# Turn between the token steps and the expert tiles: the tile plan in steps 47 to 49, the first rows normalised by ScalarE, the first products among the last outputs

## The diff under test

- The expert of each full tile and its place in the list are planned from the counts after 44 steps, by VectorE, between other work of steps 47 to 49. The number of full tiles goes from 44 to 39, that of pairs from 8 to 13; pairs stand at every third tile from tile 14 on, instead of every sixth. The early choice of one expert for the first six tiles is gone, and GpSimd plans only the halves.
- ScalarE normalises the rows of tiles 0 and 1. TensorE turns tile 0 and makes the high parts of its first two products between the last outputs; ten products of zeros stand between the outputs of the step before.
- The gating of the last step runs in pieces inside VectorE's tiles 0 to 2; its exponential is made by GpSimd as a power of e.
- The exact Gelu is written over the PSUM tile that it reads, and VectorE takes the low part from there; TensorE waits for the low part before it writes this PSUM tile again.
- Fillers at the ends of the lists are written at tile 3. Conversions of the weights sit in other slots of the step loop. GpSimd waits for the store of tile k-1 in the middle of tile k, instead of for that of k-2 at its end.

```diff
+FILL = 10
-EARLY = V
-NF = (NTOK - E * (TILE - 1) + TILE - 1) // TILE
+LOOK = 44
+SEEN = B * (1 + TQ * LOOK)
+NF = (SEEN - E * (TILE - 1) + TILE - 1) // TILE
...
-PAIR_V = 2
+PAIR_R = V // 2
+PAIR_V = (2, 5)
...
# SyncE: the first loads, now for three tiles by the plan
-            sp.wait_ge(early_ready, 1)
+            sp.wait_ge(plan_ready, 1)
             sp.wait_ge(w_low, E)
             sp.wait_ge(h_summed, NQ)
...
-                sp.wait_ge(listed[q], 16 * TQ * (NQ // U - (0 if q <= 2 else 1)) + (16 if q == U - 1 else 0))
+                sp.wait_ge(listed[q], 16 * TQ * ((LOOK - 1 - q) // U + 1) + (16 if q == U - 1 else 0))
+            for k in range(3):
+                load_rows(k, 0, TJ, start_of(k, 0))
+                if k < 2:
+                    load_weights(k, weights_of(k, 0)).then_inc(w_tile_landed[k], 16)
...
# TensorE
+                if isinstance(m, int) and m == NQ + 1:
+                    outputs(m, q, [0])
+                    for _ in range(FILL):
+                        pe.matmul(ps_ht[:, 0:128], zeros[:], zeros[:], start=True, stop=True)
+                    outputs(m, q, [1])
+                elif isinstance(m, int) and m == NQ + 2:
+                    turn(0, 0)
+                    outputs(m, q, [0])
+                    open_first()
+                    outputs(m, q, [1])
...
+            def open_first():
+
+                pe.wait_ge(w_tile_landed[0], 16)
+                pe.wait_ge(xth_ready, 1)
+                for c in range(2):
+                    for part in range(2):
+                        pe.matmul(ps_g[c], w_t[:, 0, part, c, :], xn_t[:, 0, :], start=(part == 0), stop=False)
+
+            def close_first():
+
+                pe.wait_ge(xtl_ready, 1)
+                for c in range(2):
+                    pe.matmul(ps_g[c], w_t[:, 0, 0, c, :], xn_t[:, 1, :], start=False, stop=True).then_inc(up_ready, 1)
...
# first_layer
-                    wait(pe, gelu_done, k * FC + (c + 1 - FC))
+                    wait(pe, low_done, k * FC + (c + 1 - FC))
...
-            turn(0, 0)
-            begin(0, 0, 0)
+            for m in range(NQ + 1, NQ + 3):
+                step(m, (m - 1) % U)
+            close_first()
             for_tiles(pe, tile)
...
# ScalarE
+            def normalise(k, v):
+
+                act.wait_ge(tile_landed[v], 16)
+                wait(act, xt_ready, k)
+                for j in range(TJ):
+                    last = act.activation(xn[:, j, :], lt[:, v, j, 0:HID], ACT.Identity, bias=lt[:, v, j, HID + 1:HID + 2],
+                                          scale=lt[:, v, j, HID:HID + 1])
+                last.then_inc(xn_ready, 1)
...
-                    act.activation(hidden[:, 0, c, :], ps_g[c][:], ACT.Gelu).then_inc(high_done, 1)
-                    act.activation(full[c], ps_g[c][:], ACT.Gelu).then_inc(gelu_done, 1)
+                    act.activation(hidden[:, 0, c, :], ps_g[c], ACT.Gelu).then_inc(high_done, 1)
+                    act.activation(ps_g[c], ps_g[c], ACT.Gelu).then_inc(gelu_done, 1)
...
+            step(NQ + 1, NQ % U)
+            normalise(0, 0)
             turned_high(0, 0)
-            step(NQ + 3, (NQ + 2) % U)
+            normalise(1, 1)
+            step(NQ + 2, (NQ + 1) % U)
             act.activation(warm[:], zeros[:, 0:1], ACT.Gelu)
             for_tiles(act, tile)
...
# VectorE: the plan among the steps, the last step's gating among the tiles
+                elif m == LOOK + 4:
+                    step(m, q, plan_passed)
+                elif m == LOOK + 5:
+                    step(m, q, plan_tiles)
                 else:
                     step(m, q)
...
+                if m == LOOK + 3:
+                    plan_counts()
...
-                dve.tensor_tensor(hidden[:, 1, c, :], full[c], hidden[:, 0, c, :].bitcast(F32), ALU.subtract).then_inc(low_done, 1)
+                dve.tensor_tensor(hidden[:, 1, c, :], ps_g[c], hidden[:, 0, c, :].bitcast(F32), ALU.subtract).then_inc(low_done, 1)
...
                 if combines:
                     combine(k - 1, pv)
+                if fixed and k == 0:
+                    last_moments()
+                    last_top()
                 low(k, v, 1)
+                if fixed and k == 0:
+                    last_choice()
+                if fixed and k == 1:
+                    last_shift()
                 low(k, v, 2)
...
+                if fixed and k == 0:
+                    last_places()
                 if prepares:
                     normalise(k + 2, v2, g2, range(1, TJ))
-
+                if fixed and k == 2:
+                    last_gates()
+
+            last_stats()
             for_tiles(dve, tile)
...
# GpSimd
+                if isinstance(m, int) and m == NQ + 3:
+                    pool.wait_ge(last_scaled, 1)
+                    tt(expd[:], euler[:], scaled[:], ALU.pow).then_inc(last_exp, 1)
...
-                if not (fixed and k < 2):
-
-                    pool.wait_ge(stored[(v - 2) % V], (g if v < 2 else g + 1) * (16 * TJ))
-                    pool.sem_inc(results_left, 1)
+                    if j == 1 and not (fixed and k == 0):
+
+                        pool.wait_ge(stored[(v - 1) % V], (g if v < 1 else g + 1) * (16 * TJ))
+                        pool.sem_inc(results_left, 1)
...
-            plan_full()
-            for_tiles(pool, store_tile)
+            def store(k, v, g):
+                if not (isinstance(k, int) and k == 0):
+                    store_tile(k, v, g)
+
+            store_tile(0, 0, 0)
+            step(LAST, (LAST - 1) % U)
+            for_tiles(pool, store)
```

More of the change, by code:

```diff
@@ L314, in paired, with between, pairs_upto @@
         def paired(k, v):
[L316 to L326, removed]
+            return v in PAIR_V and not (isinstance(k, int) and k < PAIR_FROM)
+        def between(table):
+            return table[:, 0, PAIR_FROM + 1:NT + 2].rearrange("o (i r) -> o i r", r=PAIR_R)[:, :, 0:PAIR_R - 1]
+        def pairs_upto(v, g):
+            return 2 * g - (3 if v == PAIR_V[0] else 2)
         def rows_landed(k, v, g):
-            if v == PAIR_V and not (isinstance(k, int) and k < PAIR_FROM):
+            if v in PAIR_V and not (isinstance(k, int) and k < V):
                 return g * 32
-            return g * 16 + (32 if isinstance(k, int) and k == NT - 1 else 16)
+            return g * 16 + 16
         def for_tiles(eng, step):
@@ new lines, in _, with fill @@
+            for k in range(3):
+                load_rows(k, 0, TJ, start_of(k, 0))
+                if k < 2:
+                    load_weights(k, weights_of(k, 0)).then_inc(w_tile_landed[k], 16)
+            def fill():
+                sp.wait_ge(ends_ready, 1)
+                for e in range(E):
+                    end = sp.value_load(base_i[0:1, e:e + 1], min_val=e * REGION, max_val=e * REGION + NTOK)
+                    sp.dma_start(lists[bass.ds(end, TILE), :].rearrange("(j p) c -> p j c", p=128), filler[:])\
+                        .then_inc(filled, 16)
+                sp.dma_start(lists[E * REGION:E * REGION + TILE, :].rearrange("(j p) c -> p j c", p=128), filler[:])\
@@ L441, in _ @@
                     .then_inc(filled, 16)
-            sp.dma_start(lists[E * REGION:E * REGION + TILE, :].rearrange("(j p) c -> p j c", p=128), filler[:])\
-                .then_inc(filled, 16)
             def load_tile(k, v, g):
                 fixed = isinstance(k, int)
-                if fixed and k == EARLY - 3:
-                    sp.wait_ge(plan_ready, 1)
+                if fixed and k == 3:
+                    fill()
+                if fixed and k == PAIR_FROM - 3:
+                    sp.wait_ge(halves_ready, 1)
@@ L467, in load_tile @@
                         load_rows(vr, 0, TJ, start)
-                if not (fixed and (k + 2 < EARLY or k + 2 >= NT)):
+                if not (fixed and k + 2 >= NT):
                     vw = (v + 2) % V
@@ L471, in load_tile @@
                     wait(sp, down_done, k * FC)
[L472 to L479, removed]
+                    load_weights(vw % 3, w_from).then_inc(w_tile_landed[vw], 16)
+                    if paired(k + 2, vw):
+                        load_weights(3, weights_of(k + 2, 1)).then_inc(pair_landed, 16)
             for_tiles(sp, load_tile)
@@ L727, in begin @@
             def begin(k, v, g):
[L729 to L736, removed]
+                pe.wait_ge(w_tile_landed[v], g * 16 + 16)
+                if paired(k, v):
+                    pe.wait_ge(pair_landed, pairs_upto(v, g) * 16)
                 pe.wait_ge(xth_ready, k + 1)
@@ L758, in tile @@
                 for c in range(FC):
+                    if fixed and k == 0 and c == 2:
+                        ranks(NQ + 3)
                     pe.wait_ge(high_done, k * FC + (c + 1))
@@ L867, in _ @@
                     step(first + (q + 1), q)
-                    if q == 4:
+                    if q == 1:
                         w1_high_part(i)
-                    if q == 5:
+                    if q == 2:
```

(139 more changed lines are left out.)

165 lines of the change are left out of this document (64 added, 101 removed).

## The program it belongs to

```python
h = tok(x, W, b, token, pos)              # 128 images, 197 tokens each, 128 wide
h = h + s5(_layernorm(h), ...)            # a linear recurrence over the 197 tokens
h = h + ffn(_layernorm(h), ...)

def ffn(x, w_gating, gamma, w1, w2):      # 6 experts, 128 -> 512 -> 128
    probs = softmax(x @ w_gating)
    gate1, idx1 = max(probs), argmax(probs)
    gate1 = gate1 / (gate1 + second_largest(probs) + 1e-9)
    # each token goes to its expert idx1 alone; the capacity holds all tokens
    xn = rms_style_layernorm(x) * gamma
    return gate1 * (gelu(xn @ w1[idx1]) @ w2[idx1])
```

## The kernel as it stood

| what | value |
|---|---|
| time, median of 3 runs | 836.68 us (836.42 to 842.56) |
| the profiled execution's own time | 837.63 us |
| its span | 835.8 us |
| TensorE (PE) busy | 812.0 us, 97% |
| VectorE (DVE) busy | 676.1 us, 81% |
| ScalarE (ACT) busy | 466.5 us, 56% |
| GpSimd (POOL) busy | 639.5 us, 77% |

### One profiled run, no edit

One profiled execution on the slowest core, in us unless ns is written; L12 is line 12 of the kernel. 1 busy time (PEld: TensorE's weight loads), 2 busy tenths in 40 slices (PEclk: granted clock), 3 DMA queues, 4 the chain that ended last, 5 costly groups with the idle time before them and its releaser, 6 DMA issues.

```text
span 835.8 us, 21484 instructions
## 1 busy us (share of the span) xinstructions
PE 812.0 (97%) x6076; PEld 754.7 (90%) x6076; DVE 676.1 (81%) x2995; ACT 466.5 (56%) x1044; POOL 639.5 (77%) x762
## 2 busy tenths in 40 slices
PE   8999999999999999999999789999999999999995
PEld 7999999999999999999999667878888888888884
DVE  6688888888888788878888878888878887888884
ACT  3433443344344443344335267877788878887783
POOL 1367888788878877887878778878777877878786
PEclk9999999999999999999999889999999999999998
DMA  9545446445544455445540554778787877878771
GB/s 262 180 165 176 144 167 208 152 143 183 185 156 168 150 186 176 154 147 184 190 146 26 161 123 132 231 239 300 235 303 259 295 261 270 286 264 294 234 284 50
DMA packets 74076, 164.38 MB, mean 197 GB/s; under 512 B 11138, under 2 KB 49819, under 8 KB 60962
## 3 DMA queue, kind: packets, MB, share of 16 engines
q1 hardware_dynamic: 59918, 136.85, 48.0%
q0 software_dynamic: 12960, 26.26, 9.9%
q10 hardware_dynamic: 1140, 0.65, 0.3%
HBM read 77.92 MB, written 28.84 MB: 128 GB/s over the span
## 4 chain that ended last, share of the span: by engine, by line
PE 90%; POOL 3%; DVE 2%; issue 2%; DMA 1%; SPq 1%; ACT 0%; POOLq 0%; DVEq 0%; ACTq 0%
PE ps_h L542 21%; PE ps_oo L565 6%; PE ps_bu L626 5%; PE ps_oo L568 5%; PE ps_oo L567 5%; PE ps_h L543 5%; PE ps_oo L681 4%; PE ps_oo L678 4%; PE ps_oo L679 4%; PE ps_bu L631 3%; PE ps_ut L601 3%; PE ps_rank L710 2%; PE ps_h L701 2%; PE ps_bu L679 2%; PE ps_bu L681 2%; PE ps_bu L678 2%
## 5 line engine op out<-in xcount | busy, mean ns | idle before, releaser
L1578 POOL DMA_INDIRECT out<-xm,place_i x208 | 247.7, 1191 | 63.6 <-issue 51.7
L1413 POOL DMA_INDIRECT lists<-rows,dest x197 | 198.0, 1005 | 54.8 <-issue 47.2
L820 ACT ACTIVATE u_b<-h_b,nmr,rs 128x128 f32<-128x128 f32 x197 | 81.3, 483 | 247.3 <-DVE nmr L1094 247.3
L542 PE MATMUL ps_h<-wm,xm 128*128 128x128 f32 x1568 | 207.5, 275 | 1.6 <-DMA xm<-x_main 1.5
L542 PEld LDWEIGHTS ps_h<-wm,xm 128*128 128x128 f32 x1568 | 191.1, 192 | 2.1 <-DMA xm<-x_main 1.7
L1371 DVE TENSOR_TENSOR hidden<-xm,hidden 128x512 fp32r<-128x512 f32 x156 | 103.7, 692 | 59.5 <-ACT xm L896 59.5
L1397 POOL TENSOR_TENSOR rows<-ve,half_t 128x8 f32<-128x8 f32 (+1 forms) x50 | 82.3, 1646 | 4.2
L543 PE MATMUL ps_h<-wt,xt 85*128 85x128 f32 x392 | 75.8, 274 | 0.0
L681 PE MATMUL ps_oo<-hidden,w_t 128*128 128x512 f32 x176 | 70.3, 399 | 1.2 <-DVE hidden L1371 1.2
L678 PE MATMUL ps_oo<-hidden,w_t 128*128 128x512 f32 x176 | 70.0, 398 | 0.0
L679 PE MATMUL ps_oo<-hidden,w_t 128*128 128x512 f32 x176 | 69.4, 394 | 0.0
(11 more groups left out here) (285 smaller groups left out, 2201.1 us busy)
## 6 DMA issues: line engine op xcount, KB each, us to landing
w_t<-w_all SPq DMA_DIRECT2D x55, 1024.0 KB, 4.9
xm<-x_main SPq DMA_DIRECT2D x47, 1024.0 KB
xm<-lists SPq DMA_DIRECT2D x44, 264.0 KB, 5.7
xt<-x_tail SPq DMA_DIRECT2D x49, 160.0 KB
out<-xm,place_i POOLq DMA_INDIRECT x208
lists<-rows,dest POOLq DMA_INDIRECT x197, 4.2
raw<-w SPq DMA_DIRECT2D x12, 256.0 KB, 5.5
xm<-lists SPq DMA_DIRECT2D x16, 132.0 KB
```

What stands on the lines that cost most here:

```text
L542: pe.matmul(ps_h[:, rows_t], xm[:, XSLOT[q], c, rows_t], wm[:, c, :], start=(c == 0), stop=False)
L820: last = act.activation(u_b[:, t, :], h_b[:, XSLOT[slot(q, 1)], t, :], ACT.Identity, bias=nmr1[:, t:t + 1], scale=rs1[:, t:t + 1])
L1413: pool.indirect_dma_start(out=lists, out_offset=bass.IndirectOffsetOnAxis(ap=dest[:, qs, t:t + 1], axis=0), in_=rows[:, qs, t, R_H:R_H + L ...
L1578: pool.indirect_dma_start(out=out, out_offset=bass.IndirectOffsetOnAxis(ap=place_i[:, v, j:j + 1], axis=0), in_=res[:, v, j, :], in_offset ...
```

## Timing with the edit

New time over old: 1.0058, so slower.

| | before | after |
|---|---|---|
| time, median of 18 runs each | 838.62 us | 843.68 us |
| ratio, 95% interval | | 1.0058 (1.0044 to 1.0072) |
| the profiled execution's own time | 837.63 us | 842.55 us |
| span | 835.8 us | 840.7 us |
| TensorE's last work starts | 825.68 us | 817.01 us |

What follows compares the result with a forecast made beforehand. TensorE, never resting in the token steps and expert tiles, was taken as the bound, with about 15 us at stake in the turn between them: 836.7 - 10.4 + 3.2 = 829.5 us, range 824 to 837.

Steps and rivals of the forecast that it cites:

- The sum: Forecast for the whole kernel: 836.7 us, less 10.4 us gained at the turn, plus 3.2 us given back, makes 829.5 us.
- the strongest way to the other side: Expert tiles: second-megabyte loads and GpSimd's store wait stall 13 pairs by 1.3 us each, about 846 us; over 1% slower: 0.09.
- The waits of the turn: Between token steps (to about 460 us) and expert tiles (from about 492 us), TensorE waits 8.2 us together.
- the wait of 3.2 us for the low part: In the turn, TensorE waits 3.21 us for the low part of the first transposed rows; expected back whole.
- that of 1.3 us for the states: In the turn, TensorE waits 1.27 us for VectorE's states; tile 0's first products fill it, 1.3 us expected back.
- the waits of 2.84 and 0.84 us: In the turn, TensorE waits for VectorE's states (2.84 us) and the first hidden low part (0.84 us).
- The low clock: TensorE's reduced clock around the turn: 3.4 us lost over 465 to 475 us, some 3.5 us more over 484.02 to 491.17.
- the first low stretch: 465 to 475 us, granted clock 0.66: 3.4 us lost, about half expected back through the filler products.
- the second window: 484.02 to 491.17 us, 7.1 us at about half speed: some 3.5 us lost, all expected back.
- Pairs: Expert tiles: 13 instead of 8 of 52 tiles are pairs, at 0.24 us a pair; 1.2 us given back.
- the moved gating and plan: VectorE's gating in tiles 0 to 2 and plan in steps 47 to 49, with little slack: 2 us given back.
- the early choice of an expert: Early choice for the first tiles, dropped by the change: some 0.5 us expected back.

## Afterwards

### Why the prediction was wrong

829.5 us was predicted, 843.68 us was measured, outside the range of 824 to 837 us, and on the other side of the kernel before (838.62 us in the same comparison).

**The main cause.** GpSimd's wait in the middle of tile k for the store of tile k-1 made the kernel slower. With the old wait (for tile k-2, at the tile's end) and all else of the change kept, the kernel took 830.04 us, 1.1% under the kernel before; with the new wait alone put into the kernel before, that one took 857.33 us, 2.2% over. What the wait does is seen in GpSimd's lag, the time from VectorE's combining of a tile to the start of the tile's fourth and last scatter; 5.0 us is about the least it can be. It is 22 to 31 us at tile 3 in every kernel, since GpSimd first scatters the last rows of the lists and plans the halves (in the kernel before also the full tiles). In the kernel before it was 29.0 us there, shrank by about 0.5 us a tile and was 5.0 us at the last one. With the mid-tile wait it shrank by next to nothing while the weights were loaded, was still 24.4 us at tile 45 and 18.2 us at the last, and the kernel ends with GpSimd's last scatter. TensorE's 8.7 us were won and 13.2 us (18.2 - 5.0) were paid behind them: 13.2 - 8.7 = 4.5 us, and the spans differ by 4.9 us. The store lands late because of the weight loads: with the mid-tile wait kept and a quarter of each load of weights from tile 20 on, the lag was down to 5.0 us at tile 30 and the kernel took 830.04 us (one run, with results that are not the reference's).

**The step that failed.** The sum went along TensorE's path alone and took GpSimd to be ready when the last products were. It had no term for GpSimd's lag, nor for the new wait. The lag could be read in the kernel before: GpSimd's last scatter of tile 3 started 29.0 us after its rows were combined, and its busy share of 0.80 from 500 to 700 us (159.98 of 200 us) was an engine working off a debt, not one with a fifth of its time to spare. The new wait was named as part of the strongest way to the other side, with about 846 us, but by another mechanism, a stall of 1.3 us at each of the 13 pairs on the path of the sum, and a chance of 0.09 for over 1% slower. That 843.68 us lies near 846 us doesn't bear this mechanism out: TensorE never rested in the tiles (100.00 us busy of the 100 from 700 us on), and the 13 pairs are still there in the kernel of 830.04 us.

**The waits of the turn.** That the wait of 3.2 us for the low part and that of 1.3 us for the states would go was right; none over 0.85 us is left in TensorE's turn. The sum had left the waits of 2.84 and 0.84 us in place: filler products now cover the first but for 0.20 us, which gives no time back by itself, and the second became three of 0.43, 0.41 and 0.23 us. New are waits of 0.33 and 0.85 us. TensorE's first product of tile 0's second layer moved from 489.51 to 481.07 us.

**The clock.** The low clock had been priced at 3.4 us before the long wait and 3.5 us behind it, half of the first and all of the second to come back. In the changed kernel the granted clock is 1.00 from 465 to 500 us, so both came back. Both had been priced too high, as a part of the first low stretch lay in the wait before 466.77 us, and a part of the second window ran at full clock. Of the kernel before (window, length, busy time of the engines; the third number from the end is the granted clock):

```profile
466.77:475.00 8.23, 8.06 (x45) 7.49 (x45) 5.69 (x32) 3.15 (x9) 6.10 (x9) 0.64 0.81 242
484.02:491.17 7.15, 6.30 (x22) 4.50 (x22) 3.10 (x18) 5.63 (x12) 4.76 (x5) 0.60 0.11 38
```

A clock of 0.64 over 8.23 us is 3.0 us lost, and one of 0.60 over 7.15 us is 2.9 us (estimates from these rows). Without the ten filler products the clock was 0.83 from 465 to 475 us and the kernel about 1 us slower, of which the traces show 0.3 us in the turn.

**What was given back.** Pairs were put at 1.2 us, the moved gating and plan at 2 us. TensorE's last embedding products start at 458.17 instead of 457.80 us, 0.4 us later with the plan in steps 47 to 49. The output products behind them start 1.0 us later (463.96 instead of 462.99 us) and in a second profile of code that is the same up to there 1.9 us later (464.85 us), so the cost of the plan is known only to about 1 us. From the second layer of tile 0 to the turning of the last result it is 336.2 us before and 335.9 us after (825.68 - 489.51 and 817.01 - 481.07), so five more pairs and the gating of the last step together cost nothing that is seen there.

**What was luck.** The gains had been added up to 10.4 us, though their terms give 10.2 (3.2 + 1.3 + 3.5 + 1.7 + 0.5). TensorE was done 8.7 us earlier where the sum said 7.2, because less was given back than expected and all of the earlier low clock returned instead of half. The 0.5 us put on the early choice of an expert was not seen apart. With the cause of the loss taken away, the kernel took 830.04 us, 0.5 us from the forecast. Part of this nearness is luck: some terms were too large and others too small, and the kernel before took 839.16 us beside it, not the 836.7 us from which the sum went, so that the gain was 9.1 us by the medians and 7.3 us by the spans of two profiles. The terms on TensorE's path were right in their direction, and the missing term decided.

### What to carry to other kernels

An engine off the critical path can carry a debt: compare when it does the work of a tile with when that work was ready, at the first tile and at the last, before its busy share is taken as slack. A wait for one's own store belongs so far behind its issue that the landing under the real DMA load is over or nearly so: here GpSimd's wait two scatters (2.55 us) behind the store left 13 us to pay at the end, and the wait for the same store four scatters (5.1 us) behind it left nothing (829.89 us). When a store and large loads share the DMA engines, and the loads are paced by another engine, a tight wait for the store can tie the waiting engine to that pace, so that it doesn't catch up.

### What the runs showed of the hardware that was not expected

- A scatter's landing depends on the weight loads of another queue. With 1 MB loads GpSimd's wait for its store was up to 3.9 us. With loads of 256 KB from tile 20 on the waits for stores fell from 7.9 to 1.5 us over 610 to 650 us.
- VectorE slows GpSimd's scatters when it takes the low part of the Gelu from two SBUF inputs: 1168 ns in the mean, against 974 to 976 ns when one input lies in PSUM, with VectorE's own instruction as long either way (692 ns before, 680 to 691 ns after). The 0.2 us are a mean: of the 208 scatters of the kernel before, 125 run beside such a VectorE instruction and take 1.33 us in the mean and up to 2.0 us, the other 83 take 0.99 us (counted in its timeline). The Trainium skill, page "SBUF — State Buffer", section "SBUF: two separate sides", says that VectorE and GpSimd share a pair of ports as an exclusive lock, which a VectorE operation with two SBUF inputs takes against GpSimd operations that read SBUF. The trace agrees for the scatters; that VectorE is ever held up by them is not seen. ScalarE's copy of the Gelu moved between SBUF and PSUM together with VectorE's input, and the two were not varied apart.
